# Two attention layers: row sums taken by ScalarE's accumulator on the maxima's tiles, their logarithm in the subtracted row

**Profiler page.** One profiled execution on the slowest core, in us unless ns is written; L12 is line 12 of the kernel. 1 busy time (PEld: TensorE's weight loads), 2 busy tenths in 40 slices (PEclk: granted clock), 3 DMA queues, 4 the chain that ended last, 5 costly groups with the idle time before them and its releaser, 6 DMA issues.

```text
span 210.6 us, 3593 instructions; the slowest of 8 cores (205.6 to 210.6 us)
## 1 busy us (share of the span) xinstructions
PE 198.3 (94%) x1333; PEld 134.6 (64%) x1333; DVE 156.8 (74%) x212; ACT 107.9 (51%) x207; POOL 121.4 (58%) x77
## 2 busy tenths in 40 slices
PE   8999399999899999999999999999999999979992
PEld 8964159558645447753867465475553778979982
DVE  1474169999899787987845589695976899698833
ACT  2036202575525557882849656378710576835430
POOL 8602800399998959995999975806000008792540
PEclk9999859999999999999999999999999999999998
DMA  5961850496333020000000000000000000001012
GB/s 127 249 179 40 221 153 1 107 214 156 78 88 75 3 69 12 5 0 3 0 3 0 5 0 0 0 6 0 3 2 0 0 3 0 0 3 50 0 53 100
DMA packets 8465, 10.56 MB, mean 50 GB/s; under 512 B 2880, under 2 KB 5184, under 8 KB 8448
## 3 DMA queue, kind: packets, MB, share of 16 engines
q1 hardware_dynamic: 6944, 7.38, 13.3%
q0 software_dynamic: 1072, 2.89, 5.6%
q10 hardware_dynamic: 432, 0.07, 0.2%
HBM read 2.92 MB, written 1.05 MB: 19 GB/s over the span
## 4 chain that ended last, share of the span: by engine, by line
PE 71%; DVE 19%; issue 3%; DMA 3%; ACT 2%; SPq 2%; POOL 0%; DVEq 0%; ACTq 0%; POOLq 0%
PE psum L579 14%; PE psum L567 13%; PE psum L672 12%; PE psum L617 6%; DVE mcol L955 6%; PE psum L545 4%; DVE mpart L958 4%; PE psum L594 3%; PE psum L709 3%; DVE qs L1107 3%; PE psum L747 3%; PE psum L685 2%; DMA ks<-part_hi 2%; PE psum L715 2%; PE psum L646 2%
## 5 line engine op out<-in xcount | busy, mean ns | idle before, releaser
L801 ACT ACTIVATE probs<-psum 128x512 f32<-128x512 f32 x144 | 77.3, 618 | 44.6 <-PE psum L567 33.7
L955 DVE TENSOR_REDUCE mcol<-psum 128x1 f32<-128x1024 f32 x60 | 70.2, 1216 | 10.3 <-PE psum L672 10.1
L904 POOL TENSOR_TENSOR acc<-acc,probs 128x1024 f32<-128x1024 f32 x26 | 62.3, 2415 | 9.0 <-DVE acc L1099 6.8
L567 PE MATMUL psum<-qs,ks 98*128 98x512 f32 x128 | 43.6, 427 | 0.7 <-DMA qs<-mrow 0.7
L672 PE MATMUL psum<-ks,qs 96*128 96x512 f32 x120 | 37.7, 410 | 0.0
L925 POOL TENSOR_TENSOR acc<-probs 128x1024 f32<-128x1024 f32 x4 | 10.9, 2728 | 35.7 <-ACT ks L803 35.7
L567 PEld LDWEIGHTS psum<-qs,ks 98*128 98x128 f32 x128 | 23.0, 188 | 12.7 <-DVE mcol L955 3.5
L579 PE MATMUL psum<-probs,vt 128*32 128x512 f32 x256 | 30.8, 598 | 0.0
L672 PEld LDWEIGHTS psum<-ks,qs 96*128 96x128 f32 x120 | 21.0, 189 | 9.7 <-DVE mcol L955 2.3
L904 POOL TENSOR_TENSOR acc<-probs 128x1024 f32<-128x1024 f32 x8 | 19.9, 2503 | 8.7 <-ACT probs L801 8.7
L1099 DVE TENSOR_TENSOR acc<-acc,probs 128x1024 f32<-128x1024 f32 x14 | 16.9, 1216 | 3.1 <-POOL acc L904 2.3
(11 more groups left out here) (102 smaller groups left out, 259.4 us busy)
## 6 DMA issues: line engine op xcount, KB each, us to landing
y<-in_x SPq DMA_DIRECT2D x4, 256.0 KB, 5.5
qs<-part_hi SPq DMA_DIRECT2D x16, 64.0 KB, 2.0
qs<-part_lo SPq DMA_DIRECT2D x16, 64.0 KB, 2.0
qs<-attn SPq DMA_DIRECT2D x16, 64.0 KB, 2.5
ks<-attn POOLq DMA_DIRECT2D x8, 128.0 KB, 4.3
ks<-part_lo POOLq DMA_DIRECT2D x7, 128.0 KB, 3.9
wqkv<-in_qkv_wT SPq DMA_DIRECT2D x3, 256.0 KB, 7.9
ks<-part_hi POOLq DMA_DIRECT2D x6, 128.0 KB, 4.0
```

Source lines behind the costliest of these rows:

```text
L567: mm(dst, ks[g][0:ROWS, j, blk * P:(blk + 1) * P], qs[g][0:ROWS, c, j, :], start=True, stop=True).then_inc(s_st, 1)
L801: last = nc.scalar.activation(probs[:, n % PRING, part], src, ACT.Exp, scale=SCALE if i < 0 else 1.0)
L904: pool.tensor_tensor(a, first, probs[:, n % PRING, :], ALU.add).then_inc(s_addp, 1)
L955: last = dve.reduce_max(mcol[:, col:col + 1], bank_pair(e), AX.XY)
```

**Timings so far.**

- median of 3 runs (lowest, highest): 213.17 us (211.66, 213.21)
- the profiled execution: time, span of its slowest core: 212.45 us, 210.6 us
- spans of the 8 cores: 205.6 to 210.6 us
- TensorE matmul busy: 198.3 us (94%)
- VectorE busy: 156.8 us (74%)
- GpSimd busy: 121.4 us (58%)
- ScalarE busy: 107.9 us (51%)
- chain that ended last, by engine: TensorE 71%, VectorE 19%, ScalarE 2%

**Task.**

```
# layer one, x is (256, 1024) on each core: 8 heads of 32 channels
h   = groupnorm(x, 32 groups) * gn_w + gn_b
q, k, v = qkv_w @ h + qkv_b            # per head 32 x 1024
s   = 32**-0.25
w   = softmax((q*s)^T (k*s), axis=keys)     # 1024 x 1024 per head
x   = x + proj_w @ (v w^T) + proj_b
# layer two, one head, 32 channels for q and k, 256 for v
q, k, v = Wq @ x, Wk @ x, Wv @ x
attn = softmax(q^T k, axis=keys)            # 1024 x 1024
out  = gamma * (v attn^T) + x
```

**Patch.** In chunks one and four and in layer two, the sums no longer come from the exponentials with the keys on the partitions. ScalarE takes a second exponential in place on the maxima's PSUM tile, with the negated maximum as its bias, and its accumulator gives the row's sum (RS, RS1). It then takes the logarithm of the sums and the exponential of the negated logarithm (LN); VectorE corrects the logarithm by one Newton step (log + sum * inverse - 1) and subtracts it from the negated maximum (NM). So the subtracted row holds the maximum plus the logarithm of the sum, and the exponential of the scores is the normalised probability. The additions, sums, spreads and multiplications for those chunks and all of layer two are gone. Chunks two and three keep the old way, with all 28 additions on GpSimd and none on VectorE or directly on TensorE. Layer two's gamma goes into the values. The first head's and layer two's maxima now use two banks at once, with one VectorE instruction instead of two. The scale of the scores goes into the norm's weights and the biases, and the square root of the group norm is an exponential of half a logarithm, so that one table set serves. The turns and banks of all engines are new.

```diff
-SCALE = float(CH) ** -0.5
+SCALE = float(CH) ** -0.25
+ROW_SUMS = (0, 3)
+NORMED = ROW_SUMS
+TOTALLED = [ci for ci in range(4) if ci not in NORMED]
+TABLES = "natural_log_exp_and_others"
-ADDER = ("-PPPPPPT","-PPPPVPT","-PPPPVPT","-PVVVVVT")
+ADDER = ("RRRRRRRR", "-PPPPPPP", "-PPPPPPP", "RRRRRRRR")
-AWAKE = {("G1", 0): 27, ("G2", 0): 2, ("G1", 1): 7, ("G2", 1): 3}
+AWAKE = {("G1", 0): 20, ("G2", 0): 2, ("G1", 1): 7, ("G2", 1): 3}
...
# TensorE: when a bank of the maxima is free again
-                if last[0] == "QA":
+                if last[0] == "MM" and last[1] in ROW_SUMS:
+                    nc.tensor.wait_ge(s_total, TOTALS.index(("RS", *last[1:])) + 1)
+                elif last[0] == "M1":
+                    nc.tensor.wait_ge(s_total1, last[1] + 1)
+                elif last[0] == "QA":
...
# TensorE: the row is transposed once its logarithm is in
+                    if ci in NORMED:
+                        pe.wait_ge(s_shift, LOGS.index(("LN", ci, p)) + 1)
+                        src = shift[:, NORMED.index(ci), col_part(ci, p)]
...
-                elif what == "SUM1":
-                    pe.wait_ge(s_add1, 3 * (e[1] + 1))
-                    for t in range(2):
-                        last = mm(dst[:, t:t + 1], acc1[e[1] % 2][:, t * P:(t + 1) * P], pick[:, 0, 0:1], start=True, stop=True)
-                elif what in ("SPREAD1", "SPREAD2"):
-                    pe.wait_ge(s_diag, e[1] + 2)
-                    for t in range(2):
-                        last = mm(dst[:, t * P:(t + 1) * P], gammas, diag[:, t, :], start=True, stop=True)
...
# ScalarE
+            def row_sum(ci, j, tb):
+
+                e = ("MM", ci, j, tb)
+                wait_used(act, e)
...
+                nc.scalar.activation(bank_pair(e), bank_pair(e), ACT.Exp, bias=mcol[:, ci, col:col + 1],
+                                     accum_out=total).then_inc(s_total, 1)
+
+            def row_sum_l1(tb):
+
+                e = ("M1", tb)
+                wait_used(act, e)
+                nc.scalar.activation(bank_pair(e), bank_pair(e), ACT.Exp, bias=top1[:, tb:tb + 1],
+                                     accum_out=sums1[:, tb:tb + 1]).then_inc(s_total1, 1)
+
+            def log_sums(ci, p):
+
+                n, i = NORMED.index(ci), LOGS.index(("LN", ci, p))
+                cols = col_part(ci, p)
+                act.wait_ge(s_total, TOTALS.index(("RS", ci, MAX_HEADS[ci][p][-1], TB - 1)) + 1)
+                nc.scalar.activation(logs[:, n, cols], sums[:, n, cols], ACT.Ln).then_inc(s_log, 1)
+                act.wait_ge(s_log, 2 * i + 1)
+                nc.scalar.activation(inverses[:, n, cols], logs[:, n, cols], ACT.Exp, scale=-1.0).then_inc(s_log, 1)
...
# VectorE
-                    last = dve.reduce_max(mcol[:, col:col + 1], bank_pair(e), AX.XY)
+                    last = dve.reduce_max(mcol[:, ci, col:col + 1], bank_pair(e), AX.XY, negate=True)
+                elif what == "NM":
...
+                    dve.tensor_tensor(lse[:, n, cols], sums[:, n, cols], inverses[:, n, cols], ALU.mult).then_inc(s_lse, 1)
+                    dve.wait_ge(s_lse, 2 * i + 1)
+                    dve.tensor_tensor(lse[:, n, cols], lse[:, n, cols], logs[:, n, cols], ALU.add).then_inc(s_lse, 1)
+                    dve.wait_ge(s_lse, 2 * i + 2)
+                    dve.scalar_tensor_tensor(shift[:, n, cols], mcol[:, ci, cols], 1.0, lse[:, n, cols], ALU.add,
+                                             ALU.subtract).then_inc(s_shift, 1)
...
-                dve.tensor_tensor(raw, src, scale1, ALU.mult).then_inc(s_wd if m else s_sc1, 1)
-                dve.wait_ge(s_wd if m else s_sc1, turn[("PVM",)] if m else 1)
-                dve.tensor_tensor(raw, raw, y[:, m, LAST * QUARTER:(LAST + 1) * QUARTER], ALU.add).then_inc(s_done, 1)
+                dve.tensor_tensor(raw1(LAST)[:, m, :], src, y[:, m, LAST * QUARTER:(LAST + 1) * QUARTER],
+                                  ALU.add).then_inc(s_done, 1)
```

More of the change, by code:

```diff
@@ L103 @@
 VALUES1 = [("VT1", q) for q in range(4)]
[L106 to L120, removed]
+PARTS_OF = [(ci, p) for ci in range(len(CHUNKS)) for p in range(len(MAX_HEADS[ci]))]
+MAXIMA = ([("MM", ci, j, tb) for ci, p in PARTS_OF for j in MAX_HEADS[ci][p] for tb in range(TB)] +
+          [("M1", tb) for tb in range(SB)])
+UNSTACKED = 0
+FIRST_HEAD = [("QK", 0, 0, 0), ("QK", 1, 0, 0), ("QK", 1, 0, 1)]
+ROWS_OF = [("T", *part) for part in PARTS_OF] + [("T1", c) for c in range(CHUNKS1)]
+LOGS = [("LN", *part) for part in PARTS_OF if part[0] in NORMED] + [("LN1", c) for c in range(CHUNKS1)]
+TOTALS = [("RS", ci, j, tb) for ci in ROW_SUMS for j in ALL_HEADS for tb in range(TB)]
+TOTALS1 = [("RS1", tb) for tb in range(SB)]
 def unit(n):
@@ L150 @@
     "W": VALUES1,
-    "M": maxima(False),
+    "M": MAXIMA,
+    "N": ROWS_OF,
     "S": [("S", *u) for u in HALVES],
@@ L156 @@
     "Z": [e for ci in range(len(CHUNKS))
-          for e in [("ST", ci, blk) for blk in range(1, SB) if ADDER[ci][blk] == "T"] + [("SUM", ci)]],
-    "U": [("SPREAD", ci) for ci in range(len(CHUNKS))] +
-         [(what, c) for c in range(LAST) for what in ("SUM1", "SPREAD1")] + [("SUM1", LAST), ("SPREAD2", LAST)],
+          for e in [("ST", ci, blk) for blk in range(1, SB) if ADDER[ci][blk] == "T"] + [("SUM", ci)] * (ci in TOTALLED)],
+    "U": [("SPREAD", ci) for ci in TOTALLED],
 }
 SCALAR_CHAINS = {
-    "F": [("ROOT", k) for k in BLOCKS] + QUERIES_KEYS[:3] + [("TABLE",)] + QUERIES_KEYS[3:],
+    "F": [("ROOT", 0), ("BIAS",), ("ROOT", 1)] + QUERIES_KEYS,
     "H": [("H", k, 1) for k in BLOCKS],
+    "G": TOTALS,
+    "I": TOTALS1,
+    "L": LOGS,
     "X": VALUES,
@@ L167 @@
     "E": [("E", *u) for u in HALVES],
-    "C": [("C", ci) for ci in range(len(CHUNKS))] + [("C1", c) for c in range(LAST)],
-    "R": [("GAMMA",)] + [("DIAG", c) for c in range(CHUNKS1)] + [("SPREAD2", LAST)],
+    "C": [("C", ci) for ci in range(len(CHUNKS))],
 }
@@ L176 @@
     "W": VALUES1,
[L177 to L181, removed]
+    "M": MAXIMA,
+    "N": [n for e in ROWS_OF for n in [(e[0].replace("T", "NM"), *e[1:])] * (e[0] == "T1" or e[1] in NORMED) + [e]],
+    "A": [("LO", n, half) for n, half in HALVES if n >= L0_UNITS],
+    "R": [(what, ci) for ci in TOTALLED for what in ("SUM", "SPREAD")] + [("OUT1", c) for c in range(LAST)] +
+         [("FIN", m) for m in range(KT)],
 }
@@ L184 @@
     "K": [("KEYS", 0), ("KEYS", 1)] + [("KEYS", g, j) for g in range(GROUPS) for j in range(GH)][1:],
-    "A": [("A", *u) for u in adds("P")] + [("A1", c, i) for c in range(CHUNKS1) for i in range(3)],
-    "D": [("AD", *u) for u in adds("D")],
+    "A": [("A", *u) for u in adds("P")],
 }
@@ L189 @@
     "Q": [("STACK", 0, 0, 0), ("KEYS", 0), ("KEYS", 1)] + [("STACK", g, c, j) for g, c in CHUNKS for j in range(GH)][1:],
-    "T": [e for e in maxima(False) if e[0] == "T"],
+    "T": [e for e in ROWS_OF if e[0] == "T"],
     "O": [("OUT", c) for c in range(LAST)] + [("OUT", LAST, m) for m in range(KT)],
@@ L253, in attention @@
     turn = {e: i + 1 for i, e in enumerate(e for e in scalar_steps if e[0] in SCALAR_USES)}
-    turn |= {e: i + 1 for i, e in enumerate(e for e in vector_steps if e in filled or e == ("PVM",))}
+    turn |= {e: i + 1 for i, e in enumerate(e for e in vector_steps if e in filled)}
     direct = [e[1:] for e in TENSOR_CHAINS["Z"] if e[0] == "ST"]
-    col_maxima = [e[1:] for e in VECTOR_CHAINS["M"] if e[0] == "T"]
     splits = QUERIES_KEYS
@@ L319, in attention @@
         aff_b = sb("aff_b", [P, KT])
[L320 to L323, removed]
+        mcol = sb("mcol", [P, len(CHUNKS), GH * TB])
+        row_sums = sb("row_sums", [P, P]) if set(ROW_SUMS) - set(NORMED) else None
+        sums, logs, inverses, shift, lse = (sb(f"{name}", [P, len(NORMED), GH * TB])
+                                            for name in ("sums", "logs", "inverses", "shift", "lse"))
+        top1, sums1, logs1, inverses1, lse1 = (sb(f"{name}1", [P, SB]) for name in ("top", "sums", "logs", "inverses", "lse"))
         mcol1 = sb("mcol1", [P, 2, 2, ROWS])
@@ L357, in attention @@
         s_queries = [[[sem(f"s_queries{g}{c}{j}") for j in range(GH)] for c in range(2)] for g in range(GROUPS)]
-        s_table = sem("s_table")
-        s_mc = sem("s_mc")
+        s_scaled = sem("s_scaled")
+        s_ready = sem("s_ready")
+        s_total = sem("s_total")
+        s_total1 = sem("s_total1")
+        s_log = sem("s_log")
+        s_log1 = sem("s_log1")
+        s_lse = sem("s_lse")
+        s_lse1 = sem("s_lse1")
+        s_shift = sem("s_shift")
         s_mhi = sem("s_mhi")
-        s_mrow = {(ci, p): sem(f"s_mrow{ci}_{p}") for ci, p in col_maxima}
-        s_mc1 = sem("s_mc1")
+        s_mrow = {(ci, p): sem(f"s_mrow{ci}_{p}") for ci, p in PARTS_OF}
+        s_shift1 = sem("s_shift1")
         s_mhi1 = sem("s_mhi1")
@@ L373, in attention @@
         s_addp = sem("s_addp")
[L374 to L377, removed]
         s_out = sem("s_out")
@@ L418, in take_bank @@
                     assert last[1] < LAST
```

(116 more changed lines are left out.)

166 lines of the change are left out of this document (62 added, 104 removed), and 30 rows, old and new, of the table TURNS.

**Forecast.** The prediction took TensorE to bound most of the changed stretch (27.0 of 28, then 30.0 of 30 us): 11 to 12 us off it, 3 to 4 given back at the two heads, 213.2 - 8 = about 205 us, range 198.5 to 212.

**Outcome.** New time over old: 1.094, so slower.

The changed kernel is slower: 237.61 us median of 5 runs (231.48 to 240.48) against 213.21 us, also of 5 (211.66 to 231.17), of the kernel before. In some runs of either kernel the cores of one die show a lower granted clock and take some per cent longer, so every ratio here is formed without them: it is 1.094, with a 95% interval of 1.084 to 1.104. The profiled execution took 231.9 us; its cores span 224.9 to 230.1 us, where they spanned 205.6 to 210.6 us before.

What follows compares the result with a forecast made beforehand.

Steps and rivals of the forecast that it cites:

- three tiny VectorE steps: Before the first scores and layer two's: with last row sum, logarithm and exponential, some 2.5 us each, partly filled with other products.
- hold the ring of probability tiles: Chunks two and three: GpSimd, at 26.4 of 30 us, takes all additions and holds the ring; 5 us lost if so.
- The expected gain of 8 us: Whole kernel: 213.2 - 8 = about 205 us; faster by over 1% given 0.81.
- 11 to 12 us off TensorE: Direct terms 4.3, half of sums' 4.3, half of spreads' 4.4, layer two's spreads 2.5: 11.1 us, plus small column sums.
- 3 to 4 us at the two heads: Given back before the first scores and layer two's, where the row waits some 2.5 us each, partly filled.
- TensorE's clock: In the slower case, TensorE gaps in chunk one lower its clock; no separate size given.
- the ways to slower: Strongest: 10 us lost in chunk one, 5 in chunks two and three, giving 217 us; slower given 0.10.
- the danger in ScalarE: Chunk one: 18 to 20 us more work against 13.7 and 11.2 us idle; fits barely, or ScalarE and banks bind.
- The row sums' price: ScalarE: 40 accumulating exponentials over 1024 columns, 1.1 to 1.25 us each, 44 to 50 us in all.
- The groups that were to go: TensorE's direct terms, sums, spreads (11.1 us) and small column sums; VectorE's 14 block additions, two reciprocals; GpSimd's layer-two additions.

**Why the prediction was wrong.**

**The main cause.** The kernel became 9.4% slower because one VectorE instruction of 128 x 8 elements, the product of the sums and their inverses in chunk four's correction of the logarithm (layer one is worked in four chunks), took 20.56 us in place of 0.16. It has two tensor operands in SBUF, and it met a chain of GpSimd additions that ran one behind the other without a pause; it completed only when that chain ended, nine additions later. The transposed row, and with it the scores, stood behind it: TensorE waited 19.9 us, about the growth of the slowest core's span (210.6 to 230.1 us). Its granted clock was 0.63 over the idle stretch, part of it at the lower of the two levels, 1.2 GHz, once TensorE had stopped; the eight matmuls after the wait took 1.93 us against 1.07 before it.

Three runs show it. A pause of 0.56 us in GpSimd's chain before the next addition cut the stall to 2.20 us, with not one instruction of VectorE changed. The same pause four additions later made it 11.40 us, 9.20 us more, or four times 2.30. And with the correction written column by column, one tensor operand and the others as a value for each partition, it took 2.6 us beside the unbroken chain, and the kernel took 213.94 us, 1.0043 times the kernel before (0.9997 to 1.0089). That run changed the width of the instruction along with its operands. That the operands decide is read from the trace of the changed kernel too: an addition of 512 columns with one operand in PSUM and one in SBUF took 0.68 us beside the same chain.

The Trainium skill's page "SBUF — State Buffer", section "SBUF: two separate sides", says that a VectorE instruction with two SBUF inputs and a GpSimd instruction that reads SBUF contend for a shared pair of ports: whichever starts first has it for its whole instruction, and the other is blocked fully. Read as a lock on one instruction at a time, the wait would be the rest of one addition, at most 2.4 us. With the pause the trace agrees (2.20 us); without it the wait was 20.56 us, so the measurement decides: VectorE did not get in between additions that followed each other without a gap.

**Which step of the prediction failed.** It listed the correction as "three tiny VectorE steps", part of some 2.5 us in front of the first scores and of layer two's, priced by size alone; one of them took 20.56 us. It did not ask which engine would be running beside them in chunk four, and it gave nothing for that stage. It had one half of the answer in hand: it said that GpSimd was at 26.4 of 30 us already and now took all additions of chunks two and three, and feared that they would hold the ring of probability tiles that ScalarE fills. That fear was wrong. With GpSimd's later additions cut to half their columns (1284 ns in place of 2376) nothing got faster: 1.0132 (1.0016 to 1.0248). The chain did harm by having no gaps, not by holding the ring. It could go on for nine additions while ScalarE made only two more exponentials, because tiles for it lay ready in the ring, which holds 13.

The trace of before held the sign. In layer two VectorE's subtractions of two SBUF tensors took 0.68 us alone, but up to 1.66 us beside GpSimd's additions (timeline of the kernel before):

```profile
185.83 2.84 POOL L925 TENSOR_TENSOR acc<-probs 128x1024 f32<-128x1024 f32 x1
188.75 2.41 POOL L925 TENSOR_TENSOR acc<-acc 128x512 f32<-128x512 f32 x2
...
187.62 1.60 DVE L1107 TENSOR_TENSOR qs<-probs,ks 128x512 fp32r<-128x512 f32 x1
```

The subtraction starts at 187.62, while an addition runs until 188.67, and ends at 189.22, 0.55 us after it. There each addition waited for the one before, and the gap of 0.08 us was enough (the profiler's times on GpSimd are rough, so this figure is less sure than the others). In chunks two and three of the kernel before, VectorE's own additions stood in GpSimd's chain and GpSimd waited for them (6.8 us in three waits), so that the chain had gaps. The change took those additions off VectorE, and the gaps went with them; a kernel with these additions back on VectorE was not run.

**The expected gain of 8 us, without the stall, is zero.** The prediction took 11 to 12 us off TensorE and gave back 3 to 4 us at the two heads, for 205 us. The kernel with the one-tensor correction (written column by column as above, with no stall) still has all the savings and took 213.9 us. Two terms were off, and a third, TensorE's clock, stood only among the ways to slower. Medians are of eight cores; busy times are core 0's.

- Chunk one. The first exponential of the scores came at 48.4 us against 34.5 before, and the chunk's product was copied out at 84.9 against 77.1: 7.8 us lost by then. The prediction saw the danger in ScalarE, which was indeed full (23.9 of 24 us between 36 and 60 us). But with the row sums of chunk one cut from 1024 to 128 columns ScalarE was busy 15.7 of those 24 us, and the first exponential and the end of the chunk came no more than 0.2 us earlier (48.2 and 85.4 us). VectorE was full in every one of these kernels (23.6 to 23.7 of 24 us), 1.22 us for each maximum's tile. The new order puts 14 such tiles ahead of the first exponential, where it was four in halves and three whole ones, with a fourth begun. In the run with short sums the first shifted row was written at 38.1 us on core 0, but TensorE, in its order, transposed it only at 44.1 us, and VectorE split it at 44.4 us; both had other steps in between. That the order costs most of the 7.8 us is read from these traces; a kernel with the old order was not run, so it is argued, not shown.
- Behind chunk one. From its end to the end of the span the one-tensor kernel took 124.6 us against 129.8: 5.2 us gained, where 11 us of work had been taken off TensorE in all (an estimate by chunks leaves up to 3 of them to chunk one). TensorE was busy in all of the 50 us from 100 to 150 us before and in 45.1 of them after; from 160 to 180 us it was 19.1 and then 15.7. So work was removed, and much of it turned into idle time. With chunk four's row sums cut to 128 columns that stretch shrank to 121.3 us, but on cores of equal clock by only about 1.2 us; so much lay with ScalarE. GpSimd had no part: with its additions halved and an equal clock of 0.97 the stretch took 125.2 us, as without that cut. Why the rest of the freed time stood idle is not settled.
- TensorE's clock. The prediction feared that gaps would lower it, and put no price on it in its sum. In the changed order TensorE waited 1.3 to 4.0 us for the DMA of the keys before its first maxima, and from 28 to 36 us its granted clock was 0.68 to 0.92 on six cores (the two others, at 1.00, had waited 1.3 and 2.8 us). In the kernel before it was 1.00 there on the seven cores whose longest such wait was 0.6 to 1.2 us, and 0.76 on the eighth, which had waited 3.3 us. It does not explain chunk one: two cores of the one-tensor kernel kept 1.00 throughout it and ended it at 82.4 and 84.4 us, still 5.5 and 7.5 us behind the median of those seven (76.8). Behind chunk one the kernel before kept 1.00 to 200 us on every core, and no core of the one-tensor kernel did. In the run with chunk one's row sums cut, an edit that changes nothing behind that chunk, one core did, and took 122.8 us there in place of 124.6. So the clock took some 2 us of what was saved, by that one core.

**What held.** The row sums' price was nearly right: 1.11 us and 0.22 us for reading the accumulator, 1.3 us each against an estimate of 1.1 to 1.25, and 53 us for all 40 against 44 to 50. The groups that were to go went.

**What to carry to other kernels.**

When a change gives one engine a chain of work without gaps, look at every small instruction of its neighbour that reads two tensors from SBUF and on whose result others wait. Its price can be all that is left of GpSimd's chain, whatever its size. Write it with one tensor operand and per-partition values, or with an operand in PSUM, or leave a wait in the chain; one wait may not do, as here the chain, resumed, caught the next such product for 7.28 us. And a removed microsecond counts only where its engine sets the pace: in chunk one TensorE and VectorE both looked full before (23.7 and 23.6 of 24 us), so freeing TensorE alone promised little there. And set cores of equal granted clock side by side before pricing a step: here 3.3 us between two kernels shrank to 1.2.

**What the runs showed of the hardware.**

- VectorE's instruction with two SBUF tensors was not let in between GpSimd additions that followed each other without a pause: 20.56 us for nine additions, 11.40 us for five, 2.20 us for the rest of one. Its wait shows as its own busy time, not as idle time, so a profile counts it as VectorE's work.
- Instructions of VectorE beside the same chain ran undisturbed when they had one SBUF tensor with per-partition values from SBUF (at most 0.28 us each), one SBUF and one PSUM operand (0.68 us), or a PSUM operand alone (1.22 us).
- Gaps of 0.08 us (between additions that wait for each other) and 0.56 us were enough to let VectorE in.
- It also goes the other way: in the kernel before, a GpSimd addition that started while VectorE was adding two SBUF tensors took 3.34 us in place of 2.38.
- The cores of one run differed in TensorE's granted clock, and their times with it: behind chunk one of the kernel with chunk four's short sums, five cores at 1.00 took 121.2 to 121.4 us and three at 0.97 took 123.9 to 124.2.
